# Attention stage of a macaron block: who copies the maxima, who splits the weights, who adds the last totals

## The diff under test

ScalarE copies the eight maxT units, each in its place among ScalarE's units, ahead of the group's betas; a semaphore of their own counts them. GpSimd makes the low parts in the six steps of `STEP_SPLITS` before group 3 (15, 16, 19, 20, 22, 23), after that step's additions. VectorE adds the totals of weights in the last group. TensorE's wait for all of VectorE's first units ahead of step 0 becomes a wait for the last key unit, behind the wait for maxT.

```diff
+    SPLIT_BY_POOL = {step: of for step, of in STEP_SPLITS.items() if step < (GROUPS - 1) * TT}
...
-                 value_units(5) + tiles(6, 7) + [("K", 1, 0), ("K", 0, 1)] + value_units(6, 7) + [("K", 1, 1), ("betas", 0)]]
+                 value_units(5) + tiles(6, 7) + [("K", 1, 0), ("K", 0, 1)] + value_units(6, 7) + [("K", 1, 1), ("maxT", 0, 0), ("maxT", 0, 1), ("betas", 0)]]
...
# GpSimd
                     done = g * (TT - 1) + kt - 1
-                    pool.wait_ge(weight_ready, step + 1)
                     if done:
-                        pool.wait_ge(totals_added, done)
                         pool.wait_ge(terms_added, done)
-                    nc.gpsimd.tensor_tensor(weight_total[:, g % 2, :], weight_total[:, g % 2, :], block_weight[:, step % 2, :],
-                                            ALU.add).then_inc(totals_added, 1)
+                    if g + 1 < GROUPS:
+                        pool.wait_ge(weight_ready, step + 1)
+                        if done:
+                            pool.wait_ge(totals_added, done)
+                        nc.gpsimd.tensor_tensor(weight_total[:, g % 2, :], weight_total[:, g % 2, :], block_weight[:, step % 2, :],
+                                                ALU.add).then_inc(totals_added, 1)
...
+                if step in SPLIT_BY_POOL:
+                    j, chunks = SPLIT_BY_POOL[step]
+                    for c in chunks:
+                        lower(j, ATTN_COLS if j == O_ITEM else GU_COLS, c, gu_pool_done)
...
# ScalarE
+                elif u[0] == "maxT":
+                    _, g, q = u
+                    act.wait_ge(unit_full, NUMBER[u])
+                    nc.scalar.activation(qst[STACK:MAXIMA, g * HG:(g + 1) * HG, q * P:(q + 1) * P],
+                                         unit_bank(u)[0:2 * TT, :].rearrange("r (h q) -> r h q", h=HG), ACT.Copy).then_inc(maxT_copied, 1)
...
# VectorE
-                    v.tensor_copy(qst[STACK:MAXIMA, g * HG:(g + 1) * HG, q * P:(q + 1) * P],
-                                  bank[0:2 * TT, :].rearrange("r (h q) -> r h q", h=HG)).then_inc(unit_drained, 1)
...
+                if g + 1 == GROUPS and kt:
+                    total = weight_total[:, g % 2, :]
+                    v.tensor_tensor(total, total, block_weight[:, step % 2, :], ALU.add).then_inc(totals_added, 1)
...
-                dve.wait_ge(totals_added, GROUPS * (TT - 1) - 1)
                 total, mean = weight_total[:, g % 2, :], weighted[:, g % 2, :]
-                link(v.tensor_tensor(total, total, block_weight[:, step % 2, :], ALU.add))
...
-                if step in STEP_SPLITS:
+                if step in STEP_SPLITS and step not in SPLIT_BY_POOL:
                     split_gu(*STEP_SPLITS[step])
...
# TensorE
                     wait_drained(pe, ("maxT", g, QT - 1))
+                if step == 0:
+
+                    wait_drained(pe, ("K", 1, HALVES - 1))
...
-            wait_drained(pe, first_max[-1])
             for step in range(STEPS):
```

More of the change, by code:

```diff
@@ L227, in macaron_block @@
         [("own", 6), ("own", 7), ("var", 3), ("rstd", 3)]]
-    DVE_LAST = [u for u in key_order[key_order.index(first_max[0]):] if u[0] != "V"]
+    DVE_LAST = [u for u in key_order[key_order.index(first_max[0]):] if u[0] not in ("V", "maxT")]
     j = 0
@@ L247, in macaron_block @@
     for u, bank in order:
-        by = u[0] if u[0] in ("Q", "beta") else "others"
+        by = u[0] if u[0] in ("Q", "beta", "maxT") else "others"
         so_far[by] = so_far.get(by, 0) + 1
@@ L422, in macaron_block @@
         var_ready, ln_ready, shifted_ready = sem("var_ready"), sem("ln_ready"), sem("shifted_ready")
-        unit_drained, query_drained = sem("unit_drained"), sem("query_drained")
-        drained_by = {"Q": query_drained, "beta": beta_copied, "others": unit_drained}
+        unit_drained, query_drained, maxT_copied = sem("unit_drained"), sem("query_drained"), sem("maxT_copied")
+        drained_by = {"Q": query_drained, "beta": beta_copied, "maxT": maxT_copied, "others": unit_drained}
         chosen_ready, counts_ready = sem("chosen_ready"), sem("counts_ready")
@@ L428, in macaron_block @@
         gu_lo_done, dn_lo_done = sem("gu_lo_done"), sem("dn_lo_done")
-        gu_first_done = sem("gu_first_done")
+        gu_first_done, gu_pool_done = sem("gu_first_done"), sem("gu_pool_done")
         rows_lo, acts_done, acts_lo = sem("rows_lo"), sem("acts_done"), sem("acts_lo")
@@ L518, in wait_gu_split @@
             shared = int(j > GU_BASE[1])
-            engine.wait_ge(gu_lo_done, (j + 1) * GU_CHUNKS - shared)
+            by_pool = sum(len(chunks) for item, chunks in SPLIT_BY_POOL.values() if item <= j)
+            engine.wait_ge(gu_lo_done, (j + 1) * GU_CHUNKS - shared - by_pool)
+            if by_pool:
+                engine.wait_ge(gu_pool_done, by_pool)
             if shared:
@@ L1748, in last_mean @@
                 v.tensor_tensor(mean, mean, term[:, step % 2, :], ALU.add)
+                dve.wait_ge(totals_added, GROUPS * (TT - 1))
                 link(v.reciprocal(inv[:], total))
```

## The program it belongs to

```python
# x (2, 1024, 512); 16 heads of 32, key blocks of 128
def step(carry, kv):
    out, l, m = carry
    k_j, v_j = kv
    s = jnp.einsum('bhnqd,bhkd->bhnqk', qb, k_j) * scale
    m_ij = jnp.max(s, axis=-1, keepdims=True)
    p = jnp.exp(s - m_ij)
    l_ij = jnp.sum(p, axis=-1, keepdims=True)
    m_new = jnp.maximum(m, m_ij)
    alpha = jnp.exp(m - m_new)
    beta = jnp.exp(m_ij - m_new)
    l_new = alpha * l + beta * l_ij
    pv = jnp.einsum('bhnqk,bhkd->bhnqd', p, v_j)
    out_new = alpha * l / l_new * out + beta * l_ij / l_new * pv
    return ((out_new, l_new, m_new), None)
...
x = x + 0.5 * ffn(layernorm(x)); x = x + attn(layernorm(x)); x = x + 0.5 * ffn(layernorm(x))
```

## The kernel as it stood

| | us |
|---|---|
| median of 3 runs (lowest, highest) | 463.8 (461.53, 495.76) |
| profiled execution, its own time | 462.03 |
| its span on the slowest core (others 449.5 to 460.2) | 460.2 |
| TensorE (PE) busy | 410.9 (89%) |
| VectorE (DVE) busy | 312.6 (68%) |
| ScalarE (ACT) busy | 213.8 (46%) |
| GpSimd (POOL) busy | 110.8 (24%) |

### One profiled run, no edit

One profiled execution on the slowest core, in us unless ns is written; L12 is line 12 of the kernel. 1 busy time (PEld: TensorE's weight loads), 2 busy tenths in 40 slices (PEclk: granted clock), 3 DMA queues, 4 the chain that ended last, 5 costly groups with the idle time before them and its releaser, 6 DMA issues.

```text
span 460.2 us, 7991 instructions; the slowest of 8 cores (449.5 to 460.2 us)
## 1 busy us (share of the span) xinstructions
PE 410.9 (89%) x2931; PEld 320.7 (70%) x2931; DVE 312.6 (68%) x726; ACT 213.8 (46%) x350; POOL 110.8 (24%) x124
## 2 busy tenths in 40 slices
PE   3887999999999889999898799998988977799995
PEld 3576988988998778587676566665554666677862
DVE  3976557755753737999745377698998764567545
ACT  1734355655553636324421735437566143365730
POOL 0005043344336220000001024152345302033100
PEclk9897999999999989999999899999989999799999
DMA  7983345765765542536613722133860787489222
GB/s 211 339 219 100 131 140 208 255 188 174 240 216 175 206 147 95 180 117 155 115 47 99 173 62 62 44 70 80 255 194 1 204 264 204 49 259 281 88 65 96
DMA packets 23157, 71.43 MB, mean 155 GB/s; under 512 B 4879, under 2 KB 7439, under 8 KB 20546
## 3 DMA queue, kind: packets, MB, share of 16 engines
q1 hardware_dynamic: 18898, 59.11, 43.4%
q0 software_dynamic: 4208, 11.67, 9.3%
HBM read 53.91 MB, written 9.44 MB: 138 GB/s over the span
## 4 chain that ended last, share of the span: by engine, by line
PE 60%; DVE 16%; DMA 9%; issue 5%; SPq 5%; ACT 3%; POOL 1%; DVEq 0%; POOLq 0%; ACTq 0%
PE ps L1839 27%; PE ps L2004 8%; DMA rows<-h_rows,token_row 5%; PE ps L2214 4%; SPq L600 4%; PE ps L2057 3%; PE ps L2186 3%; PE ps L1935 3%; DVE block_max L1688 3%; DMA x_sb<-x 2%; PE ps L2226 2%; DVE gu_lo L1248 2%; DMA pair<-y_rows 1%; PE ps L2291 1%; PE ps L2194 1%
## 5 line engine op out<-in xcount | busy, mean ns | idle before, releaser
L1248 DVE TENSOR_TENSOR gu_lo<-gu_raw,gu_hi 128x704 fp32r<-128x704 f32 (+1 forms) x67 | 55.2, 854 | 27.8 <-ACT gu_hi L940 19.6
L813 POOL DMA_INDIRECT rows<-h_rows,token_row x31 | 35.7, 1152 | 102.0 <-DVE result_row L1388 93.6
L1688 DVE TENSOR_REDUCE block_max<-ps 128x4 f32<-128x512 f32 x64 | 42.2, 686 | 19.4 <-PE ps L2186 18.8
L940 ACT ACTIVATE gu_hi<-gu_raw 128x704 fp32r<-128x704 f32 (+1 forms) x68 | 49.7, 756 | 11.7 <-PE ps L2291 9.3
L1210 ACT ACTIVATE pair<-ps 128x1024 f32<-128x1024 f32 x32 | 32.6, 1022 | 22.9 <-PE ps L2226 22.8
L921 POOL TENSOR_TENSOR x_sb<-x_sb,block_weight 128x256 f32<-128x256 f32 x27 | 20.3, 750 | 76.6 <-DVE block_weight L1731 76.1
L1839 PE MATMUL ps<-rowsT_hi,gu_hi 128*128 128x288 f32 (+1 forms) x192 | 35.5, 308 | 2.2 <-issue 2.2
L823 POOL DMA_INDIRECT y_rows<-y_sb,result_row x20 | 21.2, 1059 | 65.7 <-ACT y_sb L1034 62.3
L1034 ACT ACTIVATE y_sb<-ps 128x512 f32<-128x512 f32 (+1 forms) x29 | 15.0, 521 | 44.7 <-PE ps L2057 22.9
L2004 PE MATMUL ps<-dn_hi,actsT 128*128 128x512 f32 (+3 forms) x102 | 35.8, 408 | 0.0
L1856 PE MATMUL ps<-const 128*128 128x128 f32 x194 | 28.4, 307 | 7.2 <-DVE counts L1648 7.2
(11 more groups left out here) (208 smaller groups left out, 879.0 us busy)
## 6 DMA issues: line engine op xcount, KB each, us to landing
gu_raw<-w_gu SPq DMA_DIRECT2D x14, 1408.0 KB
dn_raw<-w_dn SPq DMA_DIRECT2D x12, 768.0 KB
pair<-y_rows SPq DMA_DIRECT2D x10, 512.0 KB, 5.2
kst<-kT_hi SPq DMA_DIRECT2D x62, 64.0 KB, 2.0
gu_raw<-w_attn SPq DMA_DIRECT2D x3, 1024.0 KB
dn_more<-w_dn SPq DMA_DIRECT2D x4, 768.0 KB, 11.2
x_sb<-w_gu SPq DMA_DIRECT2D x2, 1408.0 KB, 9.1
x_sb<-x SPq DMA_DIRECT2D x4, 512.0 KB, 7.8
```

The lines of the kernel that those rows point to most:

```text
L813: nc.gpsimd.indirect_dma_start(out=rows[0:rows_of_block, slot, :], out_offset=None, in_=h_rows, in_offset=bass.IndirectOffsetOnAxis(ap=tok ...
L940: nc.scalar.activation(gu_hi[:, j % 2, cols], gu_raw[place][:, cols], ACT.Copy).then_inc(gu_hi_done, 1)
L1248: v.tensor_tensor(gu_lo[:, j % 2, cols], gu_raw[raw_place(j)[0]][:, cols], gu_hi[:, j % 2, cols].bitcast(F32), ALU.subtract).then_inc(gu_l ...
L1688: v.tensor_reduce(block_max[:, q, half * HALF_BLOCKS:(half + 1) * HALF_BLOCKS, h], bank.rearrange("p (j k) -> p j k", k=P), AX.X, ALU.max) ...
```

## A guess before measuring

The prediction took VectorE to set the pace between 317 and 345 us (busy 26.82 of 28). Its terms, -2.4 + 3.4 + 0.5 + 1.4 - 0.7 = +2.2 us on 461.5 to 463.8, gave 465.0 us, range 460.5 to 469.5.

## Measured

Change in run time: +1.4%.

The changed kernel takes 468.88 us (median of 8 runs, 465.94 to 471.47) against 462.49 us for the kernel before (8 runs). The ratio is 1.0139, with a 95% interval of 1.0092 to 1.0186: slower, by about 6.4 us, which is less than 2%. A later series gave 468.58 against 460.42 us, 1.0170 (1.0107 to 1.0233). (The highest values of some series come from disturbed executions; the ratios leave these out.)

A forecast was written before the change was run, and what follows sets the result against it.

The forecast's parts named there:

- mechanism for the main loss: Boundary after step 6: ScalarE copies the second maxima transpose before the betas' exponentials, making TensorE about 1.7 us later.
- smaller terms: Step 22: zero; step 0: perhaps 0.5 us later; group 3 additions: about 1.4 us more; GpSimd's tail relief: perhaps 0.7 back.
- The boundaries behind steps 6 and 14 lose 1.7 us each, 3.4 together: Boundaries after steps 6 and 14: betas wait behind ScalarE's copy, TensorE about 1.7 us later; together 3.4 us lost.
- Four narrow low parts leave a VectorE that sets the pace, for a gain of 2.4 us: Group 2, steps 15, 16, 19, 20: four 0.68 us low parts leave VectorE, about 2.7 us, 2.4 on the path.
- At the boundary behind step 22, 0.9 us of loss and two wide low parts cancel: Step 22: a loss near 0.9 us is set against the two removed low parts of the wider weights, so zero.
- The seven additions cost 1.4 us, and GpSimd's relief gives 0.7 back: Group 3: three or four 0.42 us VectorE additions precede TensorE's wait, about 1.4 us more; GpSimd's tail relief returns perhaps 0.7.
- At step 0 the betas come 0.5 us later: At step 0 the betas were claimed to come perhaps 0.5 us later, counted as +0.5 in the sum.

## Review

### Why the prediction was right in its direction and 4 us short

The prediction was 465.0 us, in a range of 460.5 to 469.5, within 2% of before; measured were 468.88 us against 462.49, 1.4% slower. Its mechanism for the main loss was right. Most of its gain was not there, and smaller terms were undersized. That the measured time lies in the range, with 0.6 us to spare, is owed to the range's width and not to the sum, which gave a loss of 2.2 us where 6.4 were measured. Intervals below run from the start of one step's scores on TensorE to the start of the next, as medians over the 8 cores of one profiled execution of each kernel.

**The main cause of the outcome is the place of the copies on ScalarE.** The kernel gives ScalarE the copies of the maxima ahead of the betas' exponentials. So the exponentials (2.0 us) start only behind a copy that waits 0.81 us for a transpose, which itself waits for VectorE, and TensorE stands still for 1.79 us before it can transpose the betas, at the boundary behind step 6. With the copies alone moved to ScalarE the kernel took 467.45 us against 459.88 (1.0176), about the whole loss; from step 1 to the output projection it lost 5.4 of the 6.5 us. With everything of the change kept, and only the exponentials put ahead of the copies at the three boundaries between groups, it took 464.41 us beside 468.58 for the changed kernel on the same chip: 4.2 us came back by order alone, 3.5 of them from step 1 to the output projection. That the copy runs on ScalarE is thus not what costs most.

- *The boundaries behind steps 6 and 14 lose 1.7 us each, 3.4 together.* Right. The interval from step 7 to 8 grew by 1.83 us (3.69 to 5.52), and those from step 15 to 17 by 1.57 (8.14 to 9.71), of which the moved low parts hide 0.3 (9.98 with the copies alone).

- *Four narrow low parts leave a VectorE that sets the pace, for a gain of 2.4 us.* This step failed. With the low parts alone moved to GpSimd the kernel took 460.57 us against 459.88, no measurable difference. The four narrow parts gave 0.32 us at step 16 and 0.47 at step 21; with what steps 22 and 23 lost and gained it was 0.65 us in all. From step 17 to 21, with low parts in steps 19 and 20, the time was 10.57 us with and without them. The prediction read a window of 28 us, 26.82 of them busy on VectorE, and took the busiest engine for the limit. That window joins two regimes. In 10.60 us of it, steps 17 to 20, TensorE was busy 10.42 us and VectorE 10.03, and in the changed kernel, with VectorE at 9.41, TensorE was at 10.41 of 10.60. TensorE's lower share of the wide window comes from the rest of it, around the boundary, where it waited 2.04 us for the maxima. The trace of the kernel before had the check in it: steps 10 to 12 of group 1 have no low part and took 2.57, 2.84 and 2.72 us, and the same steps of group 2 (18 to 20, with low parts in 19 and 20) took 2.68, 2.74 and 2.71.

- *At the boundary behind step 22, 0.9 us of loss and two wide low parts cancel.* Undersized. With the copies alone moved, the interval from step 23 to 24 grew by 1.3 us (4.21 to 5.52) and the rest of the last group by 0.5 (17.67 to 18.17). The low parts gave back only 0.4 us over steps 21 to 24. One reason is a wait of another kind. VectorE's two operations on the negated maxima took 0.32 us together in the kernel before, and 1.10 us with GpSimd at work on a low part. They are on the path, as the columns of these timelines (start, us, instruction, idle before and its releaser) show. First the kernel before:

```profile
335.28 0.32 DVE L1711 SCALAR_TENSOR_TENSOR neg_max_s<-block_max,neg_max_s 128x32 fp32r<-128x32 f32 x2
...
335.75 0.60 PE L2199 MATMUL ps<-const,neg_max_s 128*16 128x128 f32 x4 [2.04 <-DVE neg_max_s L1711]
```

  Then the changed kernel:

```profile
338.82 1.26 POOL L897 TENSOR_TENSOR gu_lo<-gu_raw,gu_hi 128x512 fp32r<-128x512 f32 x1
...
339.15 1.10 DVE L1720 SCALAR_TENSOR_TENSOR neg_max_s<-block_max,neg_max_s 128x32 fp32r<-128x32 f32 x2
...
340.40 0.60 PE L2210 MATMUL ps<-const,neg_max_s 128*16 128x128 f32 x4 [2.42 <-DVE neg_max_s L1720]
...
346.12 1.75 POOL L897 TENSOR_TENSOR gu_lo<-gu_raw,gu_hi 128x704 fp32r<-128x704 f32 x1
...
346.35 1.80 DVE L1771 TENSOR_TENSOR outT_lo<-x_sb,outT_hi 128x256 fp32r<-128x256 f32 x1
```

  TensorE waited 2.42 us for the maxima here, where it had waited 2.04. The last VectorE row took 0.42 us in the kernel before; it ends with GpSimd's row. The operations of VectorE that read PSUM, such as the block maxima, kept their 0.69 us beside GpSimd's low parts.

- *The seven additions cost 1.4 us, and GpSimd's relief gives 0.7 back.* Undersized: net of all relief the forecast was 0.7 us. With the additions alone on VectorE the last group took 1.4 us longer up to the output projection (19.05 against 17.67), net, and the kernel 463.61 us against 459.88. The runs do not tell cost and relief apart. Beside GpSimd's remaining additions one of VectorE's took 0.80 us in place of 0.42.

- *At step 0 the betas come 0.5 us later.* Not settled. The first interval was 7.1 us in every kernel with the copies on ScalarE and first, and 5.0 to 6.1 us in the three with the copies on VectorE, so 1 to 2 us; but it also waits for a transfer, and the way to it was shorter: from the first block-maximum product to the scores of step 1 it took 34.2 to 35.7 us in the former and 34.4 to 36.0 in the latter, which shows no loss.

By intervals from step 1 on, the parts nearly add up: 5.4 us for the copies, 1.5 for the additions and -0.65 for the low parts make 6.2, and the changed kernel is 6.5 us longer. The prediction had no term for TensorE's clock, and it enters here: seven cores of the changed kernel had a granted clock of 0.95 to 0.97 over this stretch and took 102.2 to 102.9 us, and one had 1.00 and took 101.1. So in the core at full clock the loss is 5.3 us, and in the others about 1.2 us more come with a lower clock. By times the parts don't add up: 1.76%, 1.00% and 0.07% are 2.8% together, against 1.4% and 1.7% measured. The time is that of the slowest of 8 cores, whose spans differ by 13.5 us in one execution of the changed kernel, outside these steps for the most part (the first block-maximum product comes between 220.6 and 230.2 us). Which core is last in each kernel, and why the additions alone cost 3.7 us in time and 1.5 in steps, was not found out.

### What to carry to other kernels

Ahead of moving work to an idle engine, ask what stands behind it in that engine's order: a copy of 0.6 us that waits for a late producer holds back everything after it, and an instruction whose input is ready should stand in front, unless the later one is wanted first (with the exponentials in front ahead of step 0 too, the scores of step 0 came 3.0 us later). Before an engine is called the limit, cut the window to one regime, and compare steps that have the item in question with steps that don't; if their intervals agree, removing it is worth little there. When the chip's time is the slowest core's, intervals between repeated marks, taken on all cores, resolve tenths of a microsecond where the kernel's time can't.

### What the runs showed of the hardware

**VectorE and GpSimd hold each other up on SBUF.** A VectorE operation with both inputs in SBUF took 0.42 us alone and 1.80 us when GpSimd had begun a subtraction of 1.75 us 0.23 us before it, and the two ended within 0.3 us of each other. The other way round, with only the additions moved, a GpSimd addition took 1.25 us in place of 0.74 when VectorE had begun a low part of 0.88 us 0.22 us before it. The Trainium skill, page "SBUF — State Buffer", section "Who interferes with whom", says that such an instruction contends with a GpSimd instruction that reads SBUF, and that one with at most one SBUF input outside the two-port modes does not. The trace agrees on both: the block maxima, read from PSUM, stayed at 0.69 us.

**The same low part costs GpSimd about twice VectorE's time.** 128x512 took 1.26 to 1.29 us on GpSimd and 0.68 on VectorE, a ratio of 1.9; 128x704 took 1.68 to 1.75 against 0.89. The Trainium skill, page "GPSIMD Engine Reference", section "3.1 Elementwise — side-by-side cycle accounting", has 1.96 for an addition of 2,048 columns, and these smaller tiles agree with it.

**The clock falls after waits, in some cores and not in others.** From the scores of step 28 to the output projection the granted clock was 1.00 in all eight cores of the kernel before and 0.85 in seven of the eight of the changed kernel, which took 11.29 us for it; the eighth, at 1.00, took 10.72. With only the additions moved it was 0.85 in two cores (11.34 and 11.35 us) and 1.00 in six (10.71 to 10.72), and with only the copies moved 1.00 in all (9.36 to 9.37). So the fall came only with the additions on VectorE, and cost about 0.6 us. The windows of the slowest core, first of the kernel before and then of the changed kernel; the clock is the third number from the end:

```profile
348.67:358.02 9.35, 7.80 (x100) 4.30 (x96) 8.38 (x16) 5.52 (x7) 6.04 (x9) 1.00 0.15 27
```

```profile
355.07:366.36 11.29, 9.21 (x101) 5.17 (x97) 10.14 (x21) 5.55 (x7) 4.06 (x5) 0.85 0.05 16
```

In this core TensorE waits 1.73 us for VectorE's term (until 361.28 us) before the clock falls. The core that kept 1.00 waited 1.73 us at the same place, so the wait alone does not decide it.

At the last boundary between groups, between the scores of steps 23 and 24, the clock was 0.62 to 0.63 in four cores of the kernel before and 1.00 in the other four, 0.56 to 0.69 in seven cores of the changed kernel (1.00 in the eighth), and 0.60 to 0.70 in all eight with only the copies moved. The same eight products took 0.64 us before TensorE's wait of 2.42 us and 1.08 us after it, in the changed kernel's timeline, and the granted clock from 342.0 to 343.8 us was 0.50, the lower of its two levels (1.2 GHz):

```profile
336.91 0.64 PE L2225 MATMUL ps<-pair,v_sb 128*32 128x256 f32 x8
...
341.94 1.08 PE L2225 MATMUL ps<-pair,v_sb 128*32 128x256 f32 x8
```
